# One token tile's combination moves from the expert loop to the end of a mixture-of-experts kernel

**Profiler page.** One profiled execution on the slowest core, in us unless ns is written; L12 is line 12 of the kernel. 1 busy time (PEld: TensorE's weight loads), 2 busy tenths in 40 slices (PEclk: granted clock), 3 DMA queues, 4 the chain that ended last, 5 costly groups with the idle time before them and its releaser, 6 DMA issues.

```text
span 292.2 us, 6335 instructions
## 1 busy us (share of the span) xinstructions
PE 269.5 (92%) x1955; PEld 209.6 (72%) x1955; DVE 187.6 (64%) x580; ACT 138.0 (47%) x419; POOL 195.8 (67%) x259
## 2 busy tenths in 40 slices
PE   8899999999999999899999999999999999984670
PEld 4555665656666889788888888888898898863440
DVE  3689999999973589925454544555553445232996
ACT  2679898898841778433332333323333333241000
POOL 7576766766535777778777877888787787873000
PEclk9999999999999999999999999999999999999796
DMA  7999978976442598888567876677767555556966
GB/s 233 377 362 337 284 258 250 365 243 185 152 127 70 128 293 265 223 173 169 113 145 164 175 164 124 139 174 167 171 111 157 98 103 84 91 70 107 353 235 220
DMA packets 31969, 55.95 MB, mean 191 GB/s; under 512 B 3777, under 2 KB 18625, under 8 KB 31937
## 3 DMA queue, kind: packets, MB, share of 16 engines
q1 hardware_dynamic: 21952, 38.77, 41.3%
q0 software_dynamic: 9984, 16.78, 30.9%
HBM read 39.91 MB, written 15.63 MB: 190 GB/s over the span
## 4 chain that ended last, share of the span: by engine, by line
PE 60%; DVE 20%; issue 7%; DMA 5%; POOL 4%; ACT 3%; DVEq 0%; ACTq 0%; POOLq 0%
PE ps L984 25%; PE ps L952 12%; PE ps L974 8%; DVE sbias L471 5%; PE ps L944 4%; POOL xe L424 3%; DVE slot_hot L568 3%; PE ps L961 2%; ACT probs L732 2%; PE ps L878 2%; DVE tok_sb L692 2%; DMA sum<-probs,index 2%; DVE tok_sb L683 2%; PE ps L863 2%; DMA xe<-table,index 2%
## 5 line engine op out<-in xcount | busy, mean ns | idle before, releaser
L435 POOL DMA_INDIRECT sum<-probs,index x48 | 75.7, 1576 | 18.5 <-issue 11.0
L984 PE MATMUL ps<-tok_sb,token_hot 128*128 128x256 bf16 x672 | 80.8, 272 | 0.0
L424 POOL DMA_INDIRECT xe<-table,index x64 | 63.7, 995 | 23.2 <-issue 17.4
L984 PEld LDWEIGHTS ps<-tok_sb,token_hot 128*128 128x128 bf16 x672 | 65.4, 97 | 13.4
L630 DVE COPY hT<-ps 96x128 f32<-96x128 f32 x64 | 18.4, 287 | 62.6 <-PE ps L961 62.3
L775 ACT ACTIVATE xeT<-ps 128x256 f32<-128x256 f32 x64 | 24.4, 383 | 71.6 <-PE ps L944 71.6
L952 PE MATMUL ps<-wgu_sb,xeT 128*128 128x192 f32 x256 | 52.3, 327 | 0.3 <-ACT xeT L775 0.3
L952 PEld LDWEIGHTS ps<-wgu_sb,xeT 128*128 128x128 f32 x256 | 40.1, 190 | 0.5 <-ACT xeT L775 0.5
L974 PE MATMUL ps<-wd_sb,hT 96*128 96x256 f32 x128 | 38.2, 381 | 0.1
L732 ACT ACTIVATE probs<-ps,sbias 128x256 f32<-128x256 f32 x64 | 29.4, 472 | 6.6 <-DVE sbias L471 6.5
L660 DVE TENSOR_TENSOR token_hot<-within,ps 128x1792 bf16<-128x1792 f16 x16 | 32.1, 2007 | 0.0
(11 more groups left out here) (114 smaller groups left out, 403.5 us busy)
## 6 DMA issues: line engine op xcount, KB each, us to landing
wgu_sb<-in_wgu SPq DMA_DIRECT2D x32, 384.0 KB, 4.0
tok_sb<-in_tok SPq DMA_DIRECT2D x16, 384.0 KB, 6.4
wd_sb<-in_wd SPq DMA_DIRECT2D x32, 192.0 KB, 4.4
sum<-zeros SPq DMA_DIRECT2D x2, 2176.0 KB, 11.0
wgu_sb<-sum SPq DMA_DIRECT2D x16, 256.0 KB, 6.1
table<-row SPq DMA_DIRECT2D x16, 160.0 KB, 2.6
out_x<-tok_sb SPq DMA_DIRECT2D x8, 256.0 KB, 2.2
xe<-table,index POOLq DMA_INDIRECT x64, 3.3
```

What stands on the lines that cost most here:

```text
L424: pool.indirect_dma_start(xe[:, r, :], None, table, bass.IndirectOffsetOnAxis(ap=index[:, e:e + 1], axis=0)).then_inc(gathered[r], 16)
L435: pool.indirect_dma_start(sums[n], bass.IndirectOffsetOnAxis(ap=index[:, e:e + 1], axis=0), ye[:, k % YRING, :], None, compute_op=ALU.add) ...
L984: mm = pe.matmul(comb_ps(t % 2), token_hot[:, t % 2, k // PARTS, :], ye_parts[:, k // PARTS, k % PARTS, :], start=(k == 0), stop=(k == HOT ...
```

**Old kernel.**

- median of 3 runs: 294.56 us (292.32 to 295.11)
- profiled execution: 293.95 us, span 292.2 us
- granted TensorE clock, mean: 0.985
- TensorE matmuls busy: 269.5 us (92%), 1955
- VectorE busy: 187.6 us (64%), 580
- ScalarE busy: 138.0 us (47%), 419
- GpSimd busy: 195.8 us (67%), 259

**Reference program.**

```python
x = x + xattn(layernorm(x), ctx, ctx)          # softmax(q^T k * scale) over d, per sequence
xf = layernorm(x)
topw, topi = top_k(softmax(xf @ router), 8)    # weights divided by their sum
h   = silu(xe @ gate[e]) * (xe @ up[e])        # xe: the up to 128 tokens of expert e
ye  = h @ down[e]
out[token] += weight * ye                      # over the token's 8 experts
x = x + out
```

**Change tried.** The loop combines tiles 0 to 14 only (`LOOPED`), 14 matmuls a step in place of 15. That is 630 matmuls in 45 steps, before 672 in 45. Behind the loop, tile 15's 6 late matmuls are followed by its 42 of the first experts, into the same PSUM bank, and one addition on VectorE takes both. The one-hot matrix of tile 15 is still made in the loop.

```diff
-PER_STEP = 15
+PER_STEP = 14
+LOOPED = TILES - 1
...
             def step_e(s, ok):
-                for t in range(TILES):
+                for t in range(LOOPED):
                     if s == last_step(t) + 1:
 
                         dve.wait_ge(comb_ready, t + 1)
...
                     if i == HOT:
-                        dve.wait_ge(comb_added, TILES)
+                        dve.wait_ge(comb_added, LOOPED)
...
                         if e == COLD_END:
-                            pe.wait_ge(comb_added, TILES)
+                            pe.wait_ge(comb_added, LOOPED)
...
-                for g in range(max(s - COMB, 0) * PER_STEP, min(max(s - COMB + 1, 0) * PER_STEP, TILES * HOT * PARTS)):
+                for g in range(max(s - COMB, 0) * PER_STEP, min(max(s - COMB + 1, 0) * PER_STEP, LOOPED * HOT * PARTS)):
...
                     mm = pe.matmul(late_ps(t), late_hot[t][:, k // PARTS, :], ye_parts[:, HOT + k // PARTS, k % PARTS, :],
-                                   start=(k == 0), stop=(k == LATE_HOT * PARTS - 1))
+                                   start=(k == 0), stop=(t < LOOPED and k == LATE_HOT * PARTS - 1))
+                if t >= LOOPED:
+                    pe.wait_ge(token_hot_ready, t + 1)
+                    for k in range(HOT * PARTS):
+                        mm = pe.matmul(late_ps(t), token_hot[:, t % 2, k // PARTS, :], ye_parts[:, k // PARTS, k % PARTS, :],
+                                       start=False, stop=(k == HOT * PARTS - 1))
                 mm.then_inc(late_ready, 1)
```

**Predicted.** The prediction took GpSimd's gathers and scatters to bound the loop and VectorE's in-order additions the tail: 294.5 + 2.8 - 0.5 = 296.8 us. It predicted 296.7 us, between 293.7 and 299.2 us.

**Effect.** Run time went up by 1.3%.

The changed kernel takes 296.73 us (median of 4 runs, 296.15 to 298.14), the kernel before in the same measurement 293.44 us. The ratio is 1.0132, with a 95% interval of 1.0091 to 1.0174: 1.3% slower.

A forecast was written before the change was run, and what follows sets the result against it.

The forecast's parts named there:

- The tail's price: Behind the loop: tile 15's 48 matmuls take 5.4 us, result at about 288.4, so VectorE stalls 2.8 us.
- The loop's 4.6 us: Expert loop: 42 matmuls of 0.109 us leave TensorE's loop, about 4.6 us, not expected to reach the end.
- The loop's yield: Expert loop: gain of 0 to 0.8 us, taken as 0.5, from GpSimd's shortened waits for copied results.
- One reading: Loop's end, GpSimd: nearly all of the 0.8 us to gain lies before the very last scatter, which waited 1.04 us.
- The way to the other side: Loop: GpSimd's gaps give way, the whole 4.6 us reaches the reloads, time 292.7 us; no chance of its own given.

The follow-up runs named there:

- The loop alone: Changed kernel with tile 15's 42 matmuls behind the loop left out: 294.07 us, ratio 1.0024 to the kernel before.

**Why the prediction was right.**

The main cause of the measured 1.3%: the 42 matmuls were put where VectorE, whose row of additions sets the end by then, waits for them. It stood still for 2.75 us before the last late addition. Adding the 42 matmuls there to the unchanged kernel gave 296.4 us against 292.8, with the same 2.75 us stall; moving them in the changed kernel to the front of the tail (the part behind the loop) gave 293.9 us without the stall. What the change took out of the loop did not offset this, because GpSimd's transfers, their issue and their landing, pace the loop.

- **The tail's price, forecast as 2.8 us: right.** The forecast took the time when the PSUM bank becomes free, 48 matmuls of 0.109 us and a VectorE that takes its additions in the program's order. Measured: 2.75 us. Tile 15's matmuls took the 5.4 us that were forecast and came out at 287.7 us, where the forecast had 288.4, since in that execution the tail began 0.6 us earlier.
- **The loop's 4.6 us would not arrive: right.** With the 42 matmuls simply left out the kernel took 294.1 us, none of them gained. TensorE finished its shorter steps early and then waited 4.4 us for experts' rows, 4.1 us of it for one whose gather GpSimd issued 0.8 us later than before (204.31 against 203.51 us) and which took 5.6 us to land, before 3.5. With ten gathers left out as well, 14 a step was 4.2 us faster than 15 (286.0 against 290.2 us): the gain exists, and GpSimd's transfers hid it. That pair doesn't separate their issue from their landing.
- **The loop's yield, forecast as a gain of 0.5 us: the mis-sized term.** The loop alone measured slower than the kernel before (294.07 against 292.83 us; ratio 1.0024, interval 0.9997 to 1.005), so no gain. With the 42 matmuls at the front of the tail the loss is clear of the noise (ratio 1.0042, interval 1.0009 to 1.0075), so it is small but probably real.
- **What that term left out: the landing of the scatters.** The forecast had GpSimd's transfers follow each other after 0.3 us of issue, with waits for copied results only. The list of waits that it read has, beside that line, one on the landing of an earlier scatter: three waits, 3.2 us in total (kernel before, 120 to 262 us).

  ```profile
  POOL sum L435 <- DMA sum<-probs,index: 3.2, 3, 1.2
  ```

  In the changed kernel GpSimd had got 2.0 us ahead, and one such wait of 2.54 us took it all back. All three profiled kernels with 14 a step and all their gathers wait at that scatter (2.54, 1.88 and 2.40 us), both with 15 a step don't (0.30 us). Why the landing took longer there stays open (last section).
- **One reading was wrong.** The forecast took the scatter at 260.52 us for the last and its wait of 1.04 us for a wait on TensorE's results, to be shortened. Two more scatters followed, the last at 265.06 us, after TensorE's last expert of that kind; the stretch that was read ended too early. The waits there stayed in the changed kernel (1.18 and 1.06 us), where the profile puts both down to the landing of an earlier scatter. The half microsecond of gain rested on that reading.
- **The absolute number was luck in part.** Forecast was +2.3 us on 294.5; measured was +3.3 us on 293.4 (medians 293.44 and 296.73). A base 1.1 us too high and a difference 1.0 us too small cancel to within 0.03 us of the forecast 296.7. The stall of 2.75 us and the loop's 0.7 us make up the difference, within the intervals. The outcome, 1.3% slower, fell where the forecast had put a chance of 0.32; it had given 0.62 to a time within 1%.

The way to the other side, that GpSimd's gaps give way and the full 4.6 us reach the end, fell with the run that left the 42 matmuls out: it took 294.1 us and not 289, and GpSimd's gaps of 0.3 us an issue are there in it as before.

**What to carry to other kernels.**

In a loop where two engines run side by side, an engine that is busy without a gap need not be the one that sets the pace: compare the period of each, gaps included (here 3.05 us of TensorE and 3.2 us of GpSimd with a gather and a scatter), add the waits for landings, and see which one ends last. Work moved out of such a loop must go to a stretch where its engine idles and nobody waits for the result: the same 42 matmuls cost 2.75 us at the end of the tail and nothing seen at its front. Before a row of a trace is called the last of its kind, see that nothing of that kind follows.

**What the runs showed of the hardware.**

In the changed kernel's loop TensorE waited 3.91 us for an expert's rows, and the pause cost it more than itself. The changed kernel's stretches (window, length, busy time of each engine, granted clock, DMA share, GB/s):

```profile
core 0: us, PE busy (x) PEld busy (x) DVE busy (x) ACT busy (x) POOL busy (x), PEclk, DMA share, GB/s
202.00:205.30 3.30, 3.30 (x27) 2.65 (x24) 1.73 (x5) 1.02 (x3) 2.69 (x3) 1.00 0.46 53
205.30:209.20 3.90, 0.05 (x1) 0.00 (x0) 0.00 (x0) 0.00 (x0) 3.29 (x3) 0.82 0.90 242
209.20:214.80 5.60, 5.55 (x23) 4.33 (x24) 1.04 (x4) 1.02 (x3) 4.38 (x5) 0.52 0.53 87
```

After it the granted clock is 0.52, close to the lower level of 1.2 GHz, and the next step takes 5.6 us instead of 2.95. Pause and slow step cost 6.6 us, more than the 4.6 us taken out of the loop, and TensorE turned to the last expert at 259.00 us, before at 257.96, though a step is shorter. In the run with the 42 matmuls at the front of the tail the longest pause was 2.57 us, and the clock behind it stayed at 1.00. No difference in the time is seen from that: with the 42 matmuls at the front of the tail the kernel took 293.9 us, and 294.1 us without them, where a pause of 4.05 us was followed by a clock of 0.64.

A scatter's landing varies. The one that began at 194.52 us landed after 6.6 us and held back its successor until 201.81; in the kernel before the pair at the same place, 196.56 and 201.63 us, had a landing of 3.8 us and no wait beyond the usual 0.3 us. A load of weights was issued 0.46 us behind this scatter in the changed kernel, at 194.98 us, and 2.0 us behind it in the kernel before, at 198.59. In the run with the 42 matmuls at the front of the tail it came 0.65 us behind, with a landing of 6.4 us; in the unchanged kernel with the 42 matmuls added behind the loop 2.1 us behind, with 3.9 us. These loads wait for TensorE's products, so shorter steps of TensorE move them too. That a load this close is what lengthens the landing is not shown: no run moved a load alone.
